# Fetching every 54th chunk of graph rows through SyncE's queue instead of GpSimd's gather

### What does this kernel compute?

```python
def _rgcn_layer(x, W, self_w, b, src, dst, edge_type, num_nodes):
    xW = jnp.einsum('ni,rio->rno', x, W)
    msg = xW[edge_type, src]
    agg = jax.ops.segment_sum(msg, dst, num_segments=num_nodes)
    return agg + x @ self_w + b
...
h = jax.nn.relu(_rgcn_layer(x, W1, self_w1, b1, src, dst, edge_type, N_NODES))
out = _rgcn_layer(h, W2, self_w2, b2, src, dst, edge_type, N_NODES)
...
x = x + _L0_gnn_ref(_layernorm(x), W1, self_w1, b1, W2, self_w2, b2, edge_index, edge_type_8)
x = x + _L0_ffn_ref(_layernorm(x)[None], Wr, br, W1, b1, W2, b2, gamma, beta)[0]
```

### What was edited?

Chunks 54, 108, 162, 216, 270 and 324 of each layer are skipped by GpSimd. SyncE loads their source numbers into registers, 16 at a time, and starts one transfer of 1 KB per row into one of two buffers of their own. TensorE waits for the 128 rows of such a chunk and multiplies from that buffer. SyncE's stores of `h1` and its load of the second weights stand between its batches of 16 rows.

```diff
@@ -94,12 +95,21 @@
 STEPS = max(XFAT[-1], CLEARAT[-1]) + 1
 CONV1 = [8 + i for i in range(CONV)]
 CONV2 = [SPLITAT[3 + i // 3] + 6 + 3 * (i % 3) for i in range(CONV)]
+SPP = 54
+SPC = [SPP * (i + 1) for i in range((NCH - 2) // SPP)]
+NSP = len(SPC)
+SROWS = 16
+SPB = 2
 PTR_SELF = [(SELFAT[_t], "self", _t) for _t in range(NT)]
 PTR_BOTH = sorted(PTR_SELF + [(XFAT[_t], "xf", _t) for _t in range(NT)])
 
 
 def at(table, c):
     return table.index(c) if c in table else None
+
+
+def fetched(g):
+    return 16 * sum(1 for k in range(g % GR, g + 1, GR) if k % NCH not in SPC)
 
 
 def fast_self_use(L, t):
@@ -168,6 +178,8 @@
         gam = sb("gam", [P, D])[:, :]
         colsum = sb("colsum", [P, KT, 2, NT])
 
+        sp_src = sb("sp_src", [1, NSP * EC], I32)
+        sp_rows = sb("sp_rows", [P, SPB, 2 * D], F16)
         gath = [ring[:, i * 2 * D:(i + 1) * 2 * D] for i in range(GR)]
         lnf = h_rows[:, :, :].rearrange("p t d -> p (t d)").bitcast(F32).rearrange("p (t d) -> p t d", d=D)
         xfr = ln_rows[:, :, :].rearrange("p t d -> p (t d)").bitcast(F32).rearrange("p (t d) -> p t d", d=D)
@@ -220,6 +232,8 @@
         gathered = [sem(f"gathered{i}") for i in range(GR)]
         onehot_ready = sem("onehot_ready")
         chunk_mm = sem("chunk_mm")
+        sp_src_in = sem("sp_src_in")
+        row_in = [sem(f"row_in{b}") for b in range(SPB)]
         chunk_add = sem("chunk_add")
         folded = sem("folded")
         cleared = sem("cleared")
@@ -416,12 +430,58 @@
                 eng.dma_start(Wraw[:, KT * R:, :], gS[L].rearrange("(h p) o -> p h o", p=P)).then_inc(w_in[L], 16)
 
             load_weights(0)
-            eng.wait_ge(w_lo, CONV)
-            load_weights(1)
-            for t in range(NT):
+            first = (SPC[0] - SPP + 1) * EC
+            eng.dma_start(sp_src[0:1, :].rearrange("a (i e) -> a i e", e=EC), src[first:first + SPP * EC * NSP].rearrange(
+                "(a i e) -> a i e", a=1, e=SPP * EC)[:, :, (SPP - 1) * EC:SPP * EC]).then_inc(sp_src_in, 16)
+
+            def store_h(t):
                 m = rows_of(t)
                 eng.wait_ge(h_lo, t + 1)
                 eng.dma_start(h1[P * t:P * t + m, :], h_rows[0:m, t, :]).then_inc(h_out, 16)
+
+            def fetch_rows(L, i, r0):
+                k = L * NSP + i
+                if r0 == 0:
+                    if L == 0 and i == 0:
+                        eng.wait_ge(sp_src_in, 16)
+                    if k >= SPB:
+                        j = k - SPB
+                        eng.wait_ge(chunk_mm, j // NSP * NCH + SPC[j % NSP] + 1)
+                _, row = nc.values_load_multi_w_load_instructions(
+                    sp_src[0:1, i * EC + r0:i * EC + r0 + SROWS], engines=[SP_ENGINE], min_val=0, max_val=N - 1,
+                    skip_runtime_bounds_check_because="the sources are rows of the table, for the gathers too")
+                for r in range(SROWS):
+                    eng.dma_start(sp_rows[r0 + r:r0 + r + 1, k % SPB, :],
+                                  table[L][bass.ds(row[r], 1), :]).then_inc(row_in[k % SPB], 16)
+
+            eng.wait_ge(edges_ready, 1)
+            bad = eng.value_load(order_bad, min_val=0, max_val=1)
+            with eng.If(bad == 0):
+                for L in range(2):
+                    if L == 0:
+                        eng.wait_ge(lnx_out, 16 * (len(LB) + 1))
+                    else:
+                        eng.wait_ge(h_out, 16 * NT)
+                    done = 0
+                    for i in range(NSP):
+                        for r0 in range(0, EC, SROWS):
+                            step = SPC[i] - SPP + SPP * r0 / EC
+                            if L == 0:
+                                if i == 0 and r0 == EC // 2:
+                                    eng.wait_ge(w_lo, CONV)
+                                    load_weights(1)
+                                while ENDAT[done] + 6 <= step:
+                                    store_h(done)
+                                    done += 1
+                            fetch_rows(L, i, r0)
+                    if L == 0:
+                        for t in range(done, NT):
+                            store_h(t)
+            with eng.Else():
+                eng.wait_ge(w_lo, CONV)
+                load_weights(1)
+                for t in range(NT):
+                    store_h(t)
 
             eng.dma_start(WrT, Wr.rearrange("(k p) e -> p k e", p=P)).then_inc(ffn_const_in, 16)
             eng.dma_start(brow, br.rearrange("(a e) -> a e", a=1)).then_inc(ffn_const_in, 16)
@@ -508,6 +568,8 @@
                 for L in range(2):
                     table_stored(L)
                     for c in range(NCH):
+                        if c in SPC:
+                            continue
                         g = L * NCH + c
                         if g >= GR:
                             eng.wait_ge(chunk_mm, g - GR + 1)
@@ -811,14 +873,20 @@
                             g = L * NCH + c
                             s = g % GR
                             hot = onehot[:, (L * (-(-NCH // OB)) + c // OB) % NOB, c % OB, :]
-                            eng.wait_ge(gathered[s], 16 * (g // GR + 1))
+                            if c in SPC:
+                                k = L * NSP + SPC.index(c)
+                                eng.wait_ge(row_in[k % SPB], 16 * EC * (k // SPB + 1))
+                                rows = sp_rows[:, k % SPB, :]
+                            else:
+                                eng.wait_ge(gathered[s], fetched(g))
+                                rows = gath[s]
                             eng.wait_ge(onehot_ready, L * (-(-NCH // OB)) + c // OB + 1)
                             if g >= SR:
                                 eng.wait_ge(chunk_add, g - SR + 1)
                             for h in range(KT):
                                 for part in range(2):
                                     ins = eng.matmul(pchunk[g % SR][:, h * SC:(h + 1) * SC],
-                                                     gath[s][:, part * D + h * P:part * D + (h + 1) * P], hot,
+                                                     rows[:, part * D + h * P:part * D + (h + 1) * P], hot,
                                                      start=(part == 0), stop=(part == 1))
                             ins.then_inc(chunk_mm, 1)
                         if c in SELFAT:
```

More of the change, by code:

```diff
@@ L15 @@
 DVE_ENGINE = mybir.EngineType.DVE
+SP_ENGINE = mybir.EngineType.SP
 P = 128
```

### What did one profiled run look like?

One profiled execution on the slowest core, in us unless ns is written; L12 is line 12 of the kernel. 1 busy time (PEld: TensorE's weight loads), 2 busy tenths in 40 slices (PEclk: granted clock), 3 DMA queues, 4 the chain that ended last, 5 costly groups with the idle time before them and its releaser, 6 DMA issues.

```text
span 1052.3 us, 17595 instructions
## 1 busy us (share of the span) xinstructions
PE 684.7 (65%) x5881; PEld 487.0 (46%) x5881; DVE 623.3 (59%) x1668; ACT 400.3 (38%) x709; POOL 720.0 (68%) x769
## 2 busy tenths in 40 slices
PE   0137666776667666773666776667666776759995
PEld 0025544554445444552444554445544554526675
DVE  6656465654455555542466665666666666549896
ACT  5344245533333333322234443344334432355540
POOL 4477777777777777745777777777777777128670
PEclk9998876687667877786576678667776687769998
DMA  4654334333433333322333333333333333120001
GB/s 127 220 170 133 111 110 115 111 111 111 116 111 110 111 114 110 109 74 74 106 105 104 105 106 105 106 106 106 106 106 105 106 106 106 28 93 1 21 26 53
DMA packets 51564, 106.65 MB, mean 101 GB/s; under 512 B 11981, under 2 KB 30156, under 8 KB 51468
## 3 DMA queue, kind: packets, MB, share of 16 engines
q0 software_dynamic: 31968, 87.34, 29.0%
q1 hardware_dynamic: 17972, 16.60, 4.9%
q10 hardware_dynamic: 1528, 1.51, 0.4%
HBM read 97.72 MB, written 7.68 MB: 100 GB/s over the span
## 4 chain that ended last, share of the span: by engine, by line
POOL 33%; PE 28%; DMA 19%; issue 13%; DVE 5%; SPq 1%; ACT 0%; DVEq 0%; POOLq 0%
POOL ring L514 33%; PE plin L791 10%; DMA ring<-lnx,idx 10%; DMA ring<-h,idx 7%; PE pchunk L820 5%; PE plin L784 3%; PE pchunk L886 3%; PE plin L903 2%; PE plin L779 1%; PE phi L903 1%; PE ptr L903 1%; PE ppat L886 1%; DMA xs<-in_x 1%; DMA ring<-in_L_ffn_b 1%; DVE ln_cols L949 1%
## 5 line engine op out<-in xcount | busy, mean ns | idle before, releaser
L820 PE MATMUL pchunk<-onehot,ring 128*128 128x96 f16 x2664 | 280.4, 242 | 302.2 <-DMA ring<-lnx,idx 151.5
L1115 DVE TENSOR_TENSOR agg<-agg,pchunk 128x192 f32 x666 | 235.1, 353 | 303.3 <-PE pchunk L820 273.6
L514 POOL DMA_INDIRECT ring<-h,idx x333 | 317.2, 953 | 121.0 <-issue 89.0
L514 POOL DMA_INDIRECT ring<-lnx,idx x333 | 317.4, 953 | 109.4 <-issue 81.7
L820 PEld LDWEIGHTS pchunk<-onehot,ring 128*128 128x128 f16 x2664 | 188.3, 115 | 406.8 <-DMA ring<-lnx,idx 198.1
L791 PE MATMUL plin<-W,stage 128*128 128x256 f16 (+1 forms) x1920 | 296.8, 300 | 0.0
L791 PEld LDWEIGHTS plin<-W,stage 128*128 128x128 f16 (+1 forms) x1920 | 194.9, 109 | 30.9
L1045 DVE TENSOR_TENSOR stage<-phi,stage 128x512 f16<-128x512 f32 x152 | 104.7, 689 | 60.2 <-ACT phi L605 58.6
L605 ACT ACTIVATE phi<-agg 128x512 f32<-128x512 f32 x152 | 90.0, 592 | 97.7 <-DVE stage L1045 97.7
L600 ACT ACTIVATE stage<-agg 128x1024 f16<-128x1024 f32 (+1 forms) x80 | 82.2, 1030 | 41.1 <-DVE agg L1115 41.1
L593 ACT ACTIVATE selfT<-ptr 128x512 f16<-128x512 f32 (+1 forms) x40 | 23.4, 586 | 192.5 <-PE ptr L759 192.5
(11 more groups left out here) (159 smaller groups left out, 572.4 us busy)
## 6 DMA issues: line engine op xcount, KB each, us to landing
ring<-lnx,idx POOLq DMA_INDIRECT x333, 2.8
ring<-h,idx POOLq DMA_INDIRECT x333, 2.8
turned<-in_L_gnn_W SPq DMA_DIRECT2D x2, 2048.0 KB, 10.2
h<-h_rows SPq DMA_DIRECT2D x19, 128.0 KB
out_rows<-ring SPq DMA_DIRECT2D x19, 128.0 KB, 2.5
lnx<-ln_rows SPq DMA_DIRECT2D x2, 1024.0 KB
xs<-in_x ACTq DMA_DIRECT2D x2, 512.0 KB, 5.1
xs<-in_x SPq DMA_DIRECT2D x2, 512.0 KB, 9.1
```

Of the source, the lines that this page charges most:

```text
L514: eng.indirect_dma_start(out=gath[g % GR], out_offset=None, in_=table[L][:, :], in_offset=bass.IndirectOffsetOnAxis(ap=idx[:, c:c + 1], ax ...
L820: ins = eng.matmul(pchunk[g % SR][:, h * SC:(h + 1) * SC], gath[s][:, part * D + h * P:part * D + (h + 1) * P], hot, start=(part == 0), st ...
L1115: eng.tensor_tensor(to, to, pchunk[g % SR][:, 0:KT * SC].rearrange("p (h r n) -> p h r n", h=KT, r=R), ALU.add).then_inc(chunk_add, 1)
```

### How long did it take before?

| What | Value |
|---|---|
| Time, median of 3 runs | 1056.58 us (1055.48 to 1057.93) |
| Profiled execution: time, span | 1054.14 us, 1052.3 us |
| GpSimd (POOL) busy | 720.0 us, 68% |
| TensorE (PE) busy | 684.7 us, 65%; mean granted clock 0.78 |
| VectorE (DVE) busy | 623.3 us, 59% |
| ScalarE (ACT) busy | 400.3 us, 38% |
| Idle of TensorE ahead of the chunk matmuls (line 820) | 302.2 us, 151.5 us of it ended by a gather |
| GpSimd's gathers (line 514) in the chain that ended last | 33% of the span |

### Did it help?

Run time went down by 1.4%.

The changed kernel takes 1040.41 us (median of 4 runs, 1038.88 to 1041.01) where the kernel before took 1056.03 us beside it. The ratio is 0.9856, with a 95% interval of 0.9845 to 0.9868: 15.6 us or 1.4% faster. The forecast was 1042.5 us, faster. The profiled execution of the changed kernel took 1040.63 us, its span is 1038.8 us.

A forecast was written before the change was run, and what follows sets the result against it. GpSimd's own instruction stream was taken to bound each layer from its start to its last gather. 1056.6 - 15.1 = 1041.5, plus 1 us for disturbance, gave 1042.5 us, with a range of 1040.5 to 1056.

The forecast's parts named there:

- 12 x 1.257 = 15.1 us: GpSimd's gather stream, both layers: taking 12 gathers off the path saves 1.257 us each, 15.1 us in all.
- TensorE's 302.2 us of idleness ahead of the chunk matmuls: TensorE before the chunk matmuls: it has room, idle 302.2 us, half of that for a gather.
- GpSimd's 0.30 us between gathers: GpSimd between gathers: the remainder of about 0.30 us is charged to issue and not to another engine.
- The 1 us added for disturbance: GpSimd's gathers: disturbance by 1,536 small transfers adds 1 us to the kernel's time.
- SyncE's cost per row: SyncE's row fetches: issue, address arithmetic and a shared register load take 0.45 us per row, 58 us per chunk.
- SyncE keeps up, and the second buffer lets it run ahead: SyncE at the fetched chunks: it delivers 128 rows in 58 us, within GpSimd's 66.6 us for 53 gathers.
- The weights and the stores: SyncE between row batches: h1 stores remain timely; second weights go out a few us after their wait would have ended.
- The rival that did not happen: SyncE: a register load per row, 83 us per chunk, makes TensorE wait; about 1240 us. Chance of slower overall: 0.20.

### Why was the prediction right, and which of its steps failed?

**The main cause.** GpSimd's gather stream is the path through both layers, at 1.257 us per gather, and the change takes 12 gathers out of it. Leaving them out alone, with SyncE fetching nothing and TensorE multiplying what lay in the ring, gave 1039.94 us against the changed kernel's 1040.41. Keeping SyncE's fetches and giving GpSimd its 12 gathers back gave 1054.36 us, ratio 0.9993 to the kernel before. With 6 gathers moved instead of 12 the kernel took 1047.75 us, so the gain is proportional: 7.4 us for 6, 15.6 for 12, or 1.2 to 1.3 us per gather. The traces agree: the first layer took 417.7 us from first to last gather with 333 gathers, 413.9 with 330 and 410.4 with 327. The gain was the same whether SyncE moved the rows or nobody did, so it comes from the gathers' place in GpSimd's stream and not from the bytes that they move. The prediction said 12 x 1.257 = 15.1 us for this step, and it held.

Two of its readings of the kernel before were incomplete, and neither changes the step. It said that a gather ended half of TensorE's 302.2 us of idleness ahead of the chunk matmuls; that half belongs to the gathers of layer 0, and those of layer 1 ended nearly all of the rest. It said that GpSimd's 0.30 us between gathers are charged to issue and to no other engine; 104 of these gaps are charged to TensorE, but none is longer than 0.3 us, the length of the others, so they did not hold GpSimd up. The lines give us in total, times and the longest:

```profile
PE pchunk L820 <- DMA ring<-lnx,idx: 151.5, 187, 10.1
PE pchunk L820 <- DMA ring<-h,idx: 147.6, 184, 6.6
...
POOL ring L514 <- issue: 170.7, 560, 0.3
...
POOL ring L514 <- PE pchunk L820: 31.7, 104, 0.3
```

The Trainium skill bears on this in "Perfetto Trace Analysis", section DMA Optimizations: where descriptor generation is the bottleneck, spreading DMAs over the engines that can issue them may help. The trace agrees here, with 0.953 us of busy GpSimd in each 1.257 us and a gain of 15.6 us. The runs show a condition: with every 50th or every 41st chunk moved, where SyncE fell behind GpSimd's pace, the kernel was slower than before.

**The 1 us added for disturbance was not there.** The prediction reckoned that 1,536 small transfers would slow the gathers a little. A gather's median stayed at 953 ns, and with the transfers the layers' gathers took 410.4 and 410.0 us, without them 410.2 and 410.0. The two kernels differ by 0.5 us (1040.41 and 1039.94), which the intervals do not tell from nothing. This term is half of the 2.1 us by which the time came out under the forecast of 1042.5 us. The rest is 0.6 us in the kernel before, which took 1056.03 us beside the changed one and not 1056.6, and 0.5 us of gain, 15.6 and not 15.1, with an interval of 13.9 to 16.4. So the time lies 0.1 us under the lower edge of the stated range, 1040.5 us: the range left less room below than these three small parts took together.

**SyncE's cost per row was mis-sized in its parts and nearly right in sum.** The prediction took 0.37 us for an issue, 0.05 for address arithmetic and 0.03 for a sixteenth of a register load: 0.45 us per row, 58 us per chunk. Measured were 0.225 us for the issue, 0.41 us from row to row with its register operations and gaps, and 1.23 us for a load of 16 numbers, 0.08 us per row: 0.49 us per row, 62.8 us per chunk. The issue of 0.37 us was read from a transfer of 512 KB in the kernel before, where the smallest with a register in their address, 2 KB each, took 0.28 to 0.32 us, and the load from two loads of one number each, 0.28 to 0.47 us; neither has the shape of what the change does. One size too high (the issue) and two too low (what stands around it, 0.18 and not 0.05 us, and the load) nearly cancelled, and that was luck.

**The step that failed: "SyncE keeps up, and the second buffer lets it run ahead".** In layer 0 it did not run ahead, and it was late from its first chunk on. There SyncE also stores `h1` and loads weights, began 10 us after the gathers, and was late at all six chunks; TensorE waited 22.5 us for it in sum. It ran ahead only in layer 1. Two things saved the outcome. SyncE's period of 65.8 us per chunk, with its stores in it, was just under GpSimd's 66.6 us, so the lateness did not grow. And the ring hid it: GpSimd runs up to 16 chunks ahead of TensorE, and a lateness of 8 us or less never reached it. The prediction did not reckon with the ring, so that this lateness cost nothing was luck for it. That this is a margin, and a thin one, is shown by moving every 50th chunk in place of every 54th. GpSimd then has the same number of gathers, but 61.6 us between fetched chunks where SyncE needs 65.6; the lateness grew to 32.8 us, 16.3 us of it came through to the gathers and another 5.9 us to the stretch between the layers, and the kernel took 1064.4 us, slower than before the change (1056.89 us beside it).

**The weights and the stores.** The prediction had the second layer's weights go out "a few us" later than they could. They went out at 83.9 us, some 14 us after SyncE would have been free to send them (26.7 us of waiting from about 43 us on in the kernel before). The layer's gathers took 410.4 us, with them late, and 410.2 us, with them on time in the kernel without fetches, so it cost nothing. The stores of `h1` were timely, as predicted: from the last gather of layer 0 to the first of layer 1 it was 20.3 us, after 20.8 us before the change.

**The rival that did not happen.** The prediction named as the strongest way to a slower kernel that every row would pay a register load of its own, 0.65 us per row or 83 us per chunk, and about 1240 us in all. One load serves 16 rows: 96 loads for 1536 rows. But its mechanism, SyncE slower than GpSimd between two fetched chunks, is real: with every 41st chunk moved, 63 us of SyncE's work met 50.3 us of GpSimd's, and the kernel took 1261.99 us.

### What carries over to other kernels?

When one engine's issue of transfers is the bound, a few moved to an idle queue come off at their full price, here 1.26 us each; the share that may be moved follows from dividing the slow path's time for one unit by the fast path's, with everything else that the slow queue does in that stretch counted in (here 65.8 / 1.257, some 52 gathers for each moved chunk). A deep buffer forgives a fixed lateness (here up to about 16 us) but not a rate: 5 us less of 66.6 between the moved chunks turned a gain of 15.6 us into a loss of 7.5. Size an issue by one of the same shape and a register load by one with as many registers, and test the settings on either side of the balance.

### What did the runs show of the hardware?

A transfer of one 1 KB row with a register in its address was issued by SyncE in 0.225 us. In the kernel before, those of 2 KB with a register in their address took 0.28 to 0.32 us and those of 128 to 512 KB took 0.35 to 0.41 us. A register load of 16 numbers took 1.0 to 1.6 us (median 1.23), against 0.28 to 0.47 us for one number. The Trainium skill, in "DMA: Bandwidth & Descriptors", section Latency and other measured facts, puts the floor of a tensor load at about 600 ns; the loads of 16 lie above it, and the two loads of one number in the kernel before lie below, at 278 and 470 ns, and the measurement decides.

The second path hardly shows in the DMA engines. These are the queues of the changed kernel and below them those of the kernel whose 12 chunks nobody fetched (packets, MB, share of 16 engines):

```profile
q0 software_dynamic: 31392, 85.76, 28.8%
q1 hardware_dynamic: 21056, 18.18, 5.6%
```

```profile
q0 software_dynamic: 31392, 85.76, 28.4%
q1 hardware_dynamic: 17972, 16.60, 4.9%
```

3084 more packets for 1536 rows and one small load are about two per row, and 0.7% of the engines' time.

The chain of the changed kernel is a warning of its own:

```profile
SPq 30%; PE 20%; POOL 17%; issue 16%; DMA 12%; DVE 5%; ACT 0%; DVEq 0%; POOLq 0%
```

It gives SyncE the largest share, 30% of the span or some 310 us, and yet without SyncE's fetches the kernel took 1039.94 us, 0.5 us less. In layer 0 its rows and the gathers end almost together (TensorE took up chunk 324 at 449.06 us, and the gather ahead of it landed near 42.9 + 318 x 1.257 + 2.8 = 445.4 us), and the chain follows whichever ended last. A chain says what ended last, not what would be gained.
